# A tile of row sums moved behind the operands: token rows and operands 32 bytes lower in a Perceiver layer kernel

## Chip and metric

One core of a Trainium2 chip runs the whole program in a single launch. The metric is the device time in microseconds, the median of several runs. Lower is better.

## What is computed

One layer over 256 tokens of width 512, in three parts, each added to its input `x` after a layer norm. All weights and data are 32-bit floats.

```python
x = x + xattn(layernorm(x), ctx, ctx)   # 256 queries over 4096 context rows and the 256 tokens
x = x + attn(layernorm(x))              # 16 heads, latent queries of 192 and keys/values of 128, causal
x = x + ffn(layernorm(x))               # 32 experts, 8 chosen per token, and a shared one

def xattn(x, k_cache, v_cache):
    q, k_new, v_new = x @ wq.T, x @ wk.T, x @ wv.T
    scores = q @ concat(k_cache, k_new).T / sqrt(512)
    return softmax(scores) @ concat(v_cache, v_new) @ wo.T

def ffn(x):
    # routing by sigmoid(x @ router_w) + bias, top 8 of 32 within 4 of 8 groups
    return sum(w_e * (silu(x @ gate_e) * (x @ up_e)) @ down_e) \
         + (silu(x @ sw_gate) * (x @ sw_up)) @ sw_down
```

## The kernel before

Every matrix product is made from three: an operand is split into a high part (`..._hi`, rounded by ScalarE to the matmul's 32-bit format) and a rest (`..._lo`, by VectorE), and TensorE adds up hi x hi, hi x lo and lo x hi in one bank of PSUM. In a product one operand is stationary (loaded into the array by LDWEIGHTS, 128 columns wide) and the other moves through it (256 or 512 columns here). Weights stream through two slots of `raw`, are split into `w_hi` and `w_lo`, and are used once. The order of work on each engine is written out by hand; semaphores tie the engines together; all DMAs are issued by SyncE.

The stages, in order of time: the query and key projections (`project_q`, `project_t`; tokens `xt_hi`, `xt_lo` moving, weights stationary), the scores over eight groups of 512 context rows (`score_group`: weights tiles stationary, `q_hi`/`q_lo` moving), the scores of the 256 new keys (`k_hi`/`k_lo` stationary), the values (`project_values`), the context products (`times_first`, `times_context`, `times_last`, with `add_up` for row sums: `shares` stationary), `project_out`; the second attention in eight pairs of heads (`pair_step`, with `rope_queries`, `values_pair`, `out_pair`); then the experts. The two halves of the shared expert go first with tokens stationary and weights moving (`expert_rows`), the router next, and then 32 experts in a loop of `gate_up` (48 matmuls of 256 columns, L1013: `xt_hi`/`xt_lo` moving, `w_hi`/`w_lo` stationary) and `down` (12 matmuls of 512 columns, L443, L446 and L447: `h_hi`/`h_lo`, a part of `operands`, stationary, weights moving). TensorE's lines L443, L446 and L447 are the three matmuls of the helper `product`, L451, L454 and L455 those of `added`.

The order, with bytes per partition where it matters: `raw`, `w_hi`, `w_lo` (24,576 each), `smalls` (5,632), `first_rows` (5,120), `zero_r` (512), `xn` (4,096), the small tiles `var_eps`, `power`, `rstd`, `top_row`, `row_sum` (32 each once rounded), `weights` (272, rounded to 288), `xt_hi`, `xt_lo` (4,096 each), `rope_raw`, `tops`, `parts`, `rw_hi`, `rw_lo`, more small tiles, `rope_w`, `shares`, `apart` (224, used by nothing), `operands` (47,104) and `score_rows` (34,816). `operands` is one tile from which `op(at, ...)` cuts all operands of the attention parts and of the experts' hidden rows, by offsets counted in elements; `k_hi` starts at element 2064, 16 elements behind the end of `q_lo`.

`row_sum` is written and read once, by VectorE, in `total_rows` (L1461 and L1462): the sums of the exponentials of the first attention, two per partition.

Of the kernel before, what the change touches and what calls it, by code (L numbers as in the profile page):

```python
# [35 lines left out]
P = 128  # L36
# [76 lines left out]
def perceiver_layer(nc, x, small, wq, wk, wv, wo, ctx_t, ctx_n, w_qkv, w_rope, w_mla, w_exp, out):  # L113
    with ExitStack() as ctx:
        def sb(name, shape, dt=F32):
            return ctx.enter_context(nc.sbuf_tensor(name, shape, dt))
# [16 lines left out]
        power = sb("power", [P, 6])  # L133
        rstd = sb("rstd", [P, 6])
        top_row = sb("top_row", [P, 2])
        row_sum = sb("row_sum", [P, 2])
        weights = sb("weights", [P, 2, NE])
        xt_hi = sb("xt_hi", [P, NC, T], F32R)
        xt_lo = sb("xt_lo", [P, NC, T], F32R)
# [51 lines left out]

        score_rows = sb("score_rows", [P, 2 * KEYS])
        scores = score_rows[:, :].rearrange("p (h n) -> p h n", h=2)

        def by_keys(at, n):
# [1749 lines left out]
```

## Time and profile before

| | |
|---|---|
| time, median of 3 runs | 526.18 us (526.01 to 527.01) |
| profiled execution, its own time | 527.01 us |
| its span, first to last instruction | 525.2 us |
| TensorE busy | 514.4 us, 98% |
| VectorE busy | 402.3 us, 77% |
| ScalarE busy | 301.5 us, 57% |
| GpSimd busy | 29.5 us, 6% |
| DMA | 86.25 MB, 164 GB/s over the span |

The profiled execution is one of the three runs, the slowest. Its own time is 1.8 us above its span; those 1.8 us lie before the first and behind the last instruction. A matmul's record lasts longer than its share of the engine, since matmuls are pipelined; what one costs is the distance from its start to the start of the next.

### The profile page before, as it was taken

What the parts mean: (1) busy time and instruction counts of PE and PEld (TensorE: products, weight loads), DVE (VectorE), ACT (ScalarE), POOL (GpSimd) and SP (SyncE); (2) the same over time, 40 slices, a digit from 0 to 9 for tenths busy, and PEclk for the clock granted to TensorE, in tenths of its full rate; (3) what the DMA queues carried; (4) which work ended last, traced back from release to release, by engine and by line L of the source; (5) the groups of instructions that cost most, each with busy time, mean ns of one, the idle gap of its engine ahead of it and who ended that gap; (6) DMA issues with size and microseconds to landing.
All of it is one profiled execution on the core that took longest, in us unless ns stands there. A gap on an engine that the chain in (4) does not pass through costs nothing.

```text
span 525.2 us, 10261 instructions
## 1 busy us (share of the span) xinstructions
PE 514.4 (98%) x3798; PEld 477.3 (91%) x3798; DVE 402.3 (77%) x627; ACT 301.5 (57%) x437; POOL 29.5 (6%) x49
## 2 busy tenths in 40 slices
PE   9999999999889999989999999999999999999997
PEld 7999989999679989779989999999999999999997
DVE  6777688987798878776987777768677776768675
ACT  5655567763476766637546465554646465554631
POOL 1000000000641131010000000000000000000000
PEclk9999999999999999999999999999999999999999
DMA  8765634665312322606355646465554646465521
GB/s 296 284 218 182 197 124 123 204 183 152 104 37 77 118 108 90 209 33 241 121 183 179 203 157 228 143 228 161 199 188 171 206 159 226 147 219 168 192 70 40
DMA packets 19460, 86.25 MB, mean 164 GB/s; under 512 B 2160, under 2 KB 2416, under 8 KB 19312
## 3 DMA queue, kind: packets, MB, share of 16 engines
q1 hardware_dynamic: 19440, 85.99, 48.8%
q8 instruction: 12, 0.20, 0.2%
q14 instruction: 8, 0.07, 0.0%
HBM read 85.46 MB, written 0.52 MB: 164 GB/s over the span
## 4 chain that ended last, share of the span: by engine, by line
PE 81%; DVE 10%; ACT 4%; DMA 3%; issue 2%; SPq 0%; ACTq 0%; POOL 0%; DVEq 0%; POOLq 0%
PE bank L1013 32%; PE bank L443 12%; PE bank L446 11%; PE bank L447 11%; PE bank L451 3%; DVE w_lo L296 3%; PE bank L455 3%; PE bank L454 3%; DMA raw<-w_mla_dram 2%; PE bank L497 1%; DVE score_rows L1557 1%; ACT w_hi L291 1%; DMA raw<-w_exp_dram 1%; DVE score_rows L1411 1%; DVE operands L1416 1%
## 5 line engine op out<-in xcount | busy, mean ns | idle before, releaser
L291 ACT CAST w_hi<-raw 128x768 fp32r<-128x768 f32 (+3 forms) x158 | 159.4, 1040 | 97.6 <-PE bank L1013 83.5
L296 DVE TENSOR_TENSOR w_lo<-raw,w_hi 128x1280 fp32r<-128x1280 f32 (+3 forms) x156 | 183.1, 1211 | 14.2 <-ACT w_hi L291 13.1
L1013 PE MATMUL bank<-xt_hi,w_lo 128*128 128x256 f32 x512 | 107.4, 281 | 0.0
L1013 PE MATMUL bank<-xt_hi,w_hi 128*128 128x256 f32 x512 | 107.3, 281 | 0.0
L1013 PE MATMUL bank<-xt_lo,w_hi 128*128 128x256 f32 x512 | 107.2, 281 | 0.0
L1013 PEld LDWEIGHTS bank<-xt_hi,w_hi 128*128 128x128 f32 x512 | 82.5, 188 | 2.6
L1013 PEld LDWEIGHTS bank<-xt_lo,w_hi 128*128 128x128 f32 x512 | 81.3, 190 | 0.0
L1013 PEld LDWEIGHTS bank<-xt_hi,w_lo 128*128 128x128 f32 x512 | 80.7, 190 | 0.0
L443 PE MATMUL bank<-w_hi,operands 128*128 128x512 f32 (+1 forms) x194 | 75.7, 390 | 1.5 <-DVE operands L344 1.0
L446 PE MATMUL bank<-w_lo,operands 128*128 128x512 f32 (+1 forms) x194 | 74.0, 382 | 0.0
L447 PE MATMUL bank<-w_hi,operands 128*128 128x512 f32 (+1 forms) x194 | 73.7, 380 | 0.0
L1716 DVE SCALAR_TENSOR_TENSOR first_rows<-bank,weights,first_rows 128x512 f32<-128x512 f32 x66 | 49.2, 750 | 24.9 <-PE bank L447 24.8
L1728 DVE TENSOR_TENSOR operands<-score_rows,operands 128x512 fp32r<-128x512 f32 x32 | 22.1, 692 | 40.6 <-ACT operands L1311 40.6
L451 PE MATMUL bank<-operands,w_hi 128*128 128x256 f32 x160 | 45.1, 282 | 1.0 <-DVE operands L344 0.6
L454 PE MATMUL bank<-operands,w_hi 128*128 128x256 f32 x160 | 44.2, 277 | 0.0
L455 PE MATMUL bank<-operands,w_lo 128*128 128x256 f32 x160 | 44.2, 276 | 0.0
L447 PEld LDWEIGHTS bank<-w_hi,operands 128*128 128x128 f32 x194 | 36.4, 188 | 7.6
L443 PEld LDWEIGHTS bank<-w_hi,operands 128*128 128x128 f32 x194 | 36.5, 188 | 7.5 <-DVE operands L344 1.1
L319 ACT ACTIVATE operands<-bank 128x512 fp32r<-128x512 f32 (+1 forms) x59 | 32.3, 576 | 15.6 <-PE bank L447 9.5
L446 PEld LDWEIGHTS bank<-w_lo,operands 128*128 128x128 f32 x194 | 36.5, 188 | 5.1
L1305 ACT ACTIVATE score_rows<-bank 128x512 f32<-128x512 f32 x32 | 19.2, 599 | 37.0 <-PE bank L1013 37.0
L323 DVE TENSOR_TENSOR operands<-bank,operands 128x512 fp32r<-128x512 f32 (+1 forms) x59 | 36.9, 660 | 3.6 <-ACT operands L319 2.7
(202 smaller groups left out, 865.9 us busy)
## 6 DMA issues: line engine op xcount, KB each, us to landing
raw<-w_exp_dram SPq DMA_DIRECT2D x34, 896.0 KB, 4.8
raw<-w_exp_dram SPq DMA_DIRECT2D x34, 640.0 KB, 5.6
raw<-ctx_t_dram SPq DMA_DIRECT2D x16, 512.0 KB, 5.1
raw<-ctx_n_dram SPq DMA_DIRECT2D x16, 512.0 KB, 4.2
raw<-w_mla_dram SPq DMA_DIRECT2D x8, 512.0 KB, 3.5
raw<-w_mla_dram SPq DMA_DIRECT2D x8, 448.0 KB, 3.6
raw<-wq_dram SPq DMA_DIRECT2D x4, 256.0 KB, 5.1
raw<-wk_dram SPq DMA_DIRECT2D x2, 512.0 KB, 7.2
```

What stands on the lines that cost most here:

```text
L291: act.copy(w_hi[:, t.slot, at:at + n], raw[:, t.slot, at:at + n]).then_inc(hi_split[k], 1)
L296: eng.tensor_tensor(w_lo[:, t.slot, at:at + n], raw[:, t.slot, at:at + n], w_hi[:, t.slot, at:at + n].bitcast(F32), ALU.subtract) \
L319: act.activation(hi, bank[b][rows, at:at + n], ACT.Copy, scale=scale).then_inc(ev_hi, 1)
L323: dve.tensor_tensor(lo, bank[b][rows, at:at + n], hi.bitcast(F32), ALU.subtract) \
L443: ins = pe.matmul(o, a[0], b[0], start=start, stop=False)
L446: pe.matmul(o, a[0], b[1], start=False, stop=False)
L447: return pe.matmul(o, a[1], b[0], start=False, stop=stop)
L451: ins = pe.matmul(o, a[0], b[0], start=start, stop=False, skip_group_check=True)
L454: pe.matmul(o, a[0], b[1], start=False, stop=False, skip_group_check=True)
L455: return pe.matmul(o, a[1], b[0], start=False, stop=stop, skip_group_check=True)
L1013: return pe.matmul(bank[b + u][:, m * T:m * T + T], a[:, t.slot, at + m * P:at + m * P + P], x[:, c, :], start=c == 0 and a is w_hi and x ...
L1716: dve.scalar_tensor_tensor(out=res[:, h, :], in0=bank[b][:, :], scalar=w, in1=res[:, h, :], op0=ALU.mult, op1=ALU.add).then_inc(res_done, 1)
```

## The change

The declaration of `row_sum` goes from before `weights` to behind `score_rows`. So every tile from `weights` to `score_rows` starts 32 bytes lower in its partition, the two together with all that lie between them: the tokens, `rope_raw`, `tops`, `parts`, `rw_hi`, `rw_lo`, the small tiles, `rope_w`, `shares`, `apart`, `operands`. The tiles ahead of it (`raw`, `w_hi`, `w_lo`, `smalls`, `first_rows`, `zero_r`, `xn`) stay. No instruction changes but for the addresses in it.

```diff
         top_row = sb("top_row", [P, 2])
-        row_sum = sb("row_sum", [P, 2])
         weights = sb("weights", [P, 2, NE])
         xt_hi = sb("xt_hi", [P, NC, T], F32R)
...
         score_rows = sb("score_rows", [P, 2 * KEYS])
+        row_sum = sb("row_sum", [P, 2])
         scores = score_rows[:, :].rearrange("p (h n) -> p h n", h=2)
```

## Rows read from the trace of the kernel before

**Rows 1.** The page, busy time by engine; then the core's granted clock.
```profile
PE 514.4 (98%) x3798; PEld 477.3 (91%) x3798; DVE 402.3 (77%) x627; ACT 301.5 (57%) x437; POOL 29.5 (6%) x49
...
core 0: 525.2 us, clock 1.000
```

**Rows 2.** Chain of waits: shares; first and last pass of L1013 (start, length, us).
```profile
PE 81%; DVE 10%; ACT 4%; DMA 3%; issue 2%; SPq 0%; ACTq 0%; POOL 0%; DVEq 0%; POOLq 0%
...
267.19 5.65 PE bank L1013 x48
275.61 5.65 PE bank L1013 x48
...
511.37 5.66 PE bank L1013 x48
```

**Rows 3.** Timeline of PE, one pass of L1013 (start, length in us).
```profile
258.67 0.39 PE L1013 MATMUL bank<-xt_hi,w_hi 128*128 128x256 f32 x2
...
263.09 0.28 PE L1013 MATMUL bank<-xt_hi,w_hi 128*128 128x256 f32 x1
```

**Rows 4.** Timeline of PE in the scores loop.
```profile
36.04 0.28 PE L454 MATMUL bank<-operands,w_hi 128*128 128x256 f32 x1
...
45.90 0.28 PE L454 MATMUL bank<-operands,w_hi 128*128 128x256 f32 x1
```

**Rows 5.** Timeline of PE, one `down` and the start of the next pass.
```profile
407.40 0.40 PE L443 MATMUL bank<-w_hi,operands 128*128 128x512 f32 x1
...
410.17 0.40 PE L1013 MATMUL bank<-xt_hi,w_hi 128*128 128x256 f32 x2
```

**Rows 6.** Timeline of PE, the router.
```profile
244.56 0.28 PE L446 MATMUL bank<-xt_lo,rw_hi 128*32 128x256 f32 x1
...
245.88 0.38 PE L995 MATMUL bank<-first_rows,score_rows 128*128 128x128 f32 x2
```

**Rows 7.** Timeline of PE, scores of the new keys.
```profile
64.83 0.28 PE L451 MATMUL bank<-operands 128*128 128x256 f32 x1
...
65.96 0.28 PE L454 MATMUL bank<-operands 128*128 128x256 f32 x1
```

**Rows 8.** Timeline of PE, `add_up` and the matmul behind it.
```profile
113.62 0.40 PE L599 MATMUL bank<-operands,shares 128*128 128x512 f32 x1
113.86 0.40 PE L600 MATMUL bank<-operands,shares 128*128 128x512 f32 x1
114.10 0.28 PE L443 MATMUL bank<-operands,w_hi 128*128 128x256 f32 x1
```

**Rows 9.** Timeline of PE, `rope_queries`.
```profile
140.76 0.40 PE L446 MATMUL bank<-rope_w,operands 128*128 128x512 f32 x1
140.99 0.40 PE L447 MATMUL bank<-rope_w,operands 128*128 128x512 f32 x1
```

**Rows 10.** The tile `row_sum`: who writes and reads it (ns min/median/max).
```profile
L1461 DVE TENSOR_REDUCE row_sum<-bank x1: 424/424/424, 124.6 to 124.6; 128x2 f32<-128x256 f32 x1
L1462 DVE RECIPROCAL row_inv<-row_sum x1: 165/165/165, 125.0 to 125.0; 128x2 f32<-128x2 f32 x1
```

**Rows 11.** The tile `rope_raw`: its load and its first reader.
```profile
L1116 ACT CAST rope_w<-rope_raw x2: 1057/1057/1057, 21.5 to 22.5; 128x1024 fp32r<-128x1024 f32 x2
...
L411 SPq DMA_DIRECT2D rope_raw<-w_rope_dram x1: 738/738/738, 5.1 to 5.1; - x1
...
DMA to landing us min/median/max: 10.7/10.7/10.7
```

**Rows 12.** Timeline of PE, `expert_rows`.
```profile
238.82 0.28 PE L446 MATMUL bank<-w_lo,xt_hi 128*128 128x256 f32 x1
...
240.00 0.28 PE L447 MATMUL bank<-w_hi,xt_lo 128*128 128x256 f32 x1
```

**Rows 13.** Chain of waits between the scores and the context products.
```profile
71.11 0.43 DVE score_rows L1411
...
88.41 1.14 DVE operands L1416
```

**Rows 14.** Groups by line and form: busy us, mean ns, idle before.
```profile
L291 ACT CAST w_hi<-raw 128x1024 fp32r<-128x1024 f32 x80 | 83.1, 1050 | 89.7 <-PE bank L1013 83.5 <-PE bank L447 4.6 <-DMA raw<-ctx_t_dram 1.4
```

## Prediction, made before the changed kernel was run

> **What bounds the kernel now.** I read the page first: TensorE (PE) is busy 98% of the span [rows 1], and the granted clock is 1.000 throughout, the upper level of 2.4 GHz [rows 1]. Then the chain of waits: most of it runs over PE, and from 267 us to the end it is nothing but PE, pass after pass of `gate_up` (L1013) and `down` [rows 2]. So what a moved tile can change, it must change in the time of one matmul, or in the few stretches where VectorE (DVE) and ScalarE (ACT) set the end. Third, the timeline of single PE instructions. There, equal matmuls don't take equal time, and this is what the reader is to see:
>
> - One `gate_up` pass on the chain: 48 matmuls of 256 columns in 5.65 us, 117.7 ns each; there are 30 such rows, all alike, 8.42 us apart [rows 2].
> - The one pass that starts at 257.97 us has the same tiles and shapes, and takes 113.3 ns each (39 matmuls in 4.42 us) [rows 3].
> - The scores loop, `operands` moving and `w_hi`/`w_lo` stationary: 113.3 ns (87 in 9.86 us) [rows 4].
> - A `down`, 512 columns, `w_hi`/`w_lo` moving and `operands` stationary: 230.8 ns (12 in 2.77 us) [rows 5], where twice 113.3 would be 226.7.
> - The router, `xt_hi`/`xt_lo` moving and `rw_hi`/`rw_lo` stationary: 120 ns at 256 columns (11 in 1.32 us) [rows 6].
>
> No engine makes PE wait in any of these; the difference lies inside PE, in how it reads its two operands.
>
> **Where the tiles lie.** Tiles stand one behind the other in a partition, each rounded up to 32 bytes. By the sizes in the code `w_hi` and `w_lo` start on a multiple of 128 bytes, `xt_hi` 64,960 bytes behind `w_hi` and `operands` 104,896, so both 64 beyond a multiple of 128; all slices that PE reads start at multiples of 128 from there (but for `k_hi`/`k_lo`, which add 64). I call "distance" the start of the moving operand less that of the stationary one, modulo 128. The trace then gives: distance 64, either 113.3 or 117.7 ns at 256 columns [rows 2, 3, 4]; distance 64 again, in the scores of the new keys with `k_hi` shifted by its 64 bytes, 113 ns (10 in 1.13 us) [rows 7]; distance 0, 120 ns [rows 6]; distance 96 (`shares` lies at 96, its moving operand at 64), 240 ns at 512 columns, against 226.7 [rows 8]; distance 96 with `rope_w` at 32 moving, 230 ns [rows 9]. That is my reading: two read streams meet or miss each other by their relative place, 64 is the edge between missing and meeting (which is why the same code can run at both speeds), 0 and 96 lie on the meeting side. Distance 32, the last quarter, doesn't occur in a full-size product.
>
> **The change part by part.** Nothing is added or removed; no instruction, wait or queue order changes.
>
> 1. *`row_sum` itself.* One reduction writes it (424 ns) and one reciprocal reads it (165 ns) [rows 10]. Two elements per partition at another address: 0 (bounds 0 and a tenth of a microsecond, as DVE is on the path there).
>
> 2. *`rope_raw` lands 32 bytes lower.* Its DMA is issued at 5.1 us and lands 10.7 us later, at 15.8 us; its first reader starts at 21.5 us [rows 11]. The cover is 5.7 us of earlier work on ACT; a landing half as long again would still be hidden. Cost 0. No other load writes a moved tile.
>
> 3. *`gate_up`: distance 64 becomes 32.* If 32 is on the missing side, every pass runs as the one in [rows 3]: 30 passes x 48 x 4.4 ns = 6.3 us gained. The other end: it meets as the router's does, 120 ns, 30 x 48 x 2.3 ns = 3.3 us lost. I take the gain: 0 and 96 are the slow quarters and 64 is the edge, so 32 is what is left for the fast one.
>
> 4. *The products with 512 columns and weights moving: distance 64 becomes 96.* There are 34 `down` of 12, 24 in `project_values`, 24 in `project_out`, 96 in `out_pair`: 552. Now 230.8 ns [rows 5]. At distance 96 the trace has 240 [rows 8] and 230 [rows 9]; I take 235, so 552 x 4.2 ns = 2.3 us lost. Bounds: 226.7 for all (2.3 us gained) and 240 for all (5.1 us lost).
>
> 5. *`expert_rows`*, 96 matmuls of 256 columns, weights moving, also 64 to 96: 118 ns now (10 in 1.18 us) [rows 12], already at the slow value. Taken 0, bounds 0.4 us either way (113.3 to 122).
>
> 6. *Scores, context and the q/k projections*, 384 + 384 + 96 matmuls with `operands` or tokens moving: 64 becomes 32. They run at 113.3 [rows 4]; by step 3 they stay there: 0. Upper bound: all fall into 117.7, 864 x 4.4 = 3.8 us; of that about 0.4 us (two context groups) lies under the stretch from 71 to 89 us in which the chain runs over DVE and ACT [rows 13], so 3.4 us.
>
> 7. *Products of `operands` with `operands`, of `shares` and of `rope_w`*: both sides move by 32, the distance stays: 0.
>
> 8. *A start off the 64-byte grid.* 256 columns at 2.4 GHz would be 106.7 ns and are 113.3, 512 would be 213.3 and are 226.7 at best: the surplus grows with the columns, about 0.41 ns per 64 bytes. If it is paid per 64-byte piece, a row of 1,024 bytes that starts 32 bytes into one touches 17 pieces in place of 16: 0.41 ns x 2,400 (`gate_up` and step 6) = 1.0 us. Bounds 0 and 1.0, taken 0.5.
>
> 9. *ACT and DVE on shifted tiles.* The one copy that now writes a tile 32 bytes off (`rope_w`) takes 1057 ns [rows 11], the same copy with no such shift 1050 on average [rows 14]: 0.7%. The path has ACT 4% and DVE 10% of the span [rows 2], 73 us; 0.7% of all of it is 0.5 us. Taken 0.2, bounds 0 and 0.5.
>
> Sum: -6.3 + 2.3 + 0.5 + 0.2 = -3.3 us. The profiled execution took 527.0 us for its span of 525.2; from its own time that gives 523.7. It lay 0.8 us above the median of 526.2, so for a median I say 523.0.
>
> **Rivals.**
>
> *Slower: distance 32 meets too.* The place is the set of 864 products of step 6, which now run free. If 32 behaves as the slow passes do, `gate_up` stays at 117.7, these fall to it (+3.4), the wide products lose 2.3, steps 8 and 9 take 0.7: +6.4 us, 532.6. If 32 is as bad as the router's 120, it is 3.3 more in `gate_up` and 1.8 more in step 6, some 537.5. It decides from the point where `gate_up` doesn't fall below 115.6 ns, for then its gain no longer pays the other 3.0 us. For it: 32 and 96 are both half of 64, nothing in the trace shows the two to differ, and step 6 has more to lose than to gain. Against it: 30 passes already sit at a slow value, and the only slow rows of full size with an odd 32 are of the other sign.
>
> *No change: the place doesn't matter.* The two speeds at distance 64 could be a state that one wait sets and later ones keep: the pass of [rows 3] shares every address pattern with its slow neighbours. Then the time stays at 526.2. The Trainium skill says so outright (TensorE: Matmul & The Clock Gate, "Step-by-step: what each phase is for"): the array has two independent SBUF read ports, and loading the next weights takes nothing from the running matmul. By that rule the whole sum is 0 and the time 526.2; the rows speak against it so far as the router's 120 ns and the new keys' 113 ns [rows 6, 7] are the same width on the same engine with nothing waited for. Rival and forecast also meet here if the gain of step 3 halves.
>
> *A larger gain.* The wide products lose their surplus too, 226.7 each: -6.3 - 2.3 + 0.7 = -7.9 us, 518.3. Against it stand the 240 ns of [rows 8].
>
> **How the numbers follow.** The forecast (521.5 to 524.9) has 0.40, the larger gain 0.06, no change 0.14, slower 0.40. The forecast and the slower rival are nearly even, since the quarter that decides is one no row shows; I name the forecast because the seen quarters leave it as the free one. About 0.2%, or 1.05 us, is what a measurement of this kernel can tell from no change (three runs spread over 1.0 us). Faster by more than that: 0.46; within: 0.14; slower: 0.40. The range of 8 in 10 takes in the forecast, no change and the milder slower case and leaves out the far ends: 519 to 533. The forecast's own range is 521 to 525.
>
> **What the changed kernel's profile would show.** Right: `gate_up` passes of about 5.44 to 5.5 us on the chain, a `down` of about 2.8 us, so a pitch near 8.25 in place of 8.42; scores still 113 ns; the router unchanged at 120 and the new keys at 113. Wrong if `gate_up` keeps 5.65 us or more, or if the scores rise to 118. If the pitch is unchanged and so is everything else, place is not what sets the two speeds. DVE and ACT means should stay within 1%.

## The result: 532.0 us, slower, where 523.0 was forecast

| | median | lowest to highest | runs |
|---|---|---|---|
| after | 532.01 us | 530.15 to 532.54 | 12 |
| before, beside it | 524.35 us | 519.29 to 527.84 | 12 |

The ratio after / before is 1.0162, 95% interval 1.0123 to 1.0201: slower, by 1.2 to 2.0%. The time lies in the range given (519 to 533) and on the other side of no change. The twelve runs of before fall into two groups, six from 519.3 to 522.7 us and six from 526.0 to 527.8. The three runs that the prediction started from (526.0 to 527.0) were all of the upper group, so the 526.2 it counted from was only one of two times that this kernel has. The twelve of the changed kernel lie within 2.4 us of each other.

The instructions and their order are the same on every engine. The page of the kernel after, span and busy time (profiled execution: 532.24 us):

```profile
span 530.4 us, 10261 instructions
...
PE 520.2 (98%) x3798; PEld 482.4 (91%) x3798; DVE 402.5 (76%) x627; ACT 301.3 (57%) x437; POOL 29.5 (6%) x49
...
core 0: 530.4 us, clock 1.000
```

Against [rows 1]: the granted clock is the same 1.000, VectorE and ScalarE are the same within 0.2 us, and TensorE is 5.8 us busier over the same 3798 matmuls. The chain of waits of the kernel after (shares, then first, second and last of the 30 passes of `gate_up` on the chain: start and length in us):

```profile
PE 87%; DVE 8%; ACT 3%; issue 1%; DMA 1%; ACTq 0%; DVEq 0%
...
270.11 5.70 PE bank L1013 x48
278.61 5.70 PE bank L1013 x48
...
516.42 5.70 PE bank L1013 x48
```

A pass takes 5.70 us, 118.7 ns per matmul, against 5.65 in [rows 2], and the pitch is (516.42 - 270.11) / 29 = 8.493 us against 8.420. The first of these passes starts 2.92 us later than in [rows 2]; 29 pitches add 2.1 us. That is 5.0 of the 5.2 us that the span grew. The PE timeline of the kernel after, scores, 90 matmuls from the first of these rows to the second:

```profile
36.03 0.28 PE L451 MATMUL bank<-operands,w_hi 128*128 128x256 f32 x1
...
46.71 0.28 PE L451 MATMUL bank<-operands,w_hi 128*128 128x256 f32 x1
```

118.7 ns each, against 113.3 in [rows 4]. The same timeline for one `down` of 12 and the pass behind it, `add_up`, the new keys (23 from first to last row) and the router (10 from first to last row):

```profile
411.54 0.40 PE L443 MATMUL bank<-w_hi,operands 128*128 128x512 f32 x1
...
414.34 0.40 PE L1013 MATMUL bank<-xt_hi,w_hi 128*128 128x256 f32 x2
...
109.85 0.39 PE L599 MATMUL bank<-operands,shares 128*128 128x512 f32 x1
110.08 0.39 PE L600 MATMUL bank<-operands,shares 128*128 128x512 f32 x1
...
66.65 0.28 PE L451 MATMUL bank<-operands 128*128 128x256 f32 x1
...
69.36 0.28 PE L455 MATMUL bank<-operands 128*128 128x256 f32 x1
...
247.48 0.28 PE L446 MATMUL bank<-xt_lo,rw_hi 128*32 128x256 f32 x1
...
248.63 0.28 PE L447 MATMUL bank<-xt_hi,rw_lo 128*32 128x256 f32 x1
```

`down` takes 233.3 ns a matmul (230.8 in [rows 5]). Of the three whose distance did not change, `add_up` takes 230 (240 in [rows 8]), the new keys 117.8 (113 in [rows 7]) and the router 115.0 (120 in [rows 6]). They moved all the same, in both directions; what of that is the change's doing is taken up under step 7.

The two tiles of the kernel after that steps 1 and 2 spoke of, `row_sum` and `rope_raw` (ns, shortest, median, longest; then starts):

```profile
L1461 DVE TENSOR_REDUCE row_sum<-bank x1: 425/425/425, 127.1 to 127.1; 128x2 f32<-128x256 f32 x1
L1462 DVE RECIPROCAL row_inv<-row_sum x1: 165/165/165, 127.6 to 127.6; 128x2 f32<-128x2 f32 x1
...
L1116 ACT CAST rope_w<-rope_raw x2: 1055/1058/1060, 21.5 to 22.5; 128x1024 fp32r<-128x1024 f32 x2
...
DMA to landing us min/median/max: 10.4/10.4/10.4
```

Nothing changed in them [rows 10, 11].

### The profile page after: what moved, and what is told of

Read it like the earlier page. It is cut to its first block, busy times and chain, and to the rows that moved or that the text cites. A ratio compares the mean times of both kernels' runs of the same rounds, so it can differ in the third digit from the quotient of the medians.

```text
span 530.4 us, 10261 instructions
## 1 busy us (share of the span) xinstructions
PE 520.2 (98%) x3798; PEld 482.4 (91%) x3798; DVE 402.5 (76%) x627; ACT 301.3 (57%) x437; POOL 29.5 (6%) x49
## 4 chain that ended last, share of the span: by engine, by line
PE 87%; DVE 8%; ACT 3%; issue 1%; DMA 1%; ACTq 0%; DVEq 0%
PE bank L1013 32%; PE bank L443 13%; PE bank L447 12%; PE bank L446 12%; PE bank L451 4%; PE bank L454 4%; PE bank L455 4%; DVE w_lo L296 2%; PE bank L792 1%; PE bank L812 1%; DVE score_rows L1411 1%; DVE operands L1416 1%; PE bank L773 1%; ACT w_hi L291 1%; DMA first_rows<-x_dram 1%
## 5 line engine op out<-in xcount | busy, mean ns | idle before, releaser
L1013 PE MATMUL bank<-xt_hi,w_lo 128*128 128x256 f32 x512 | 107.6, 281 | 0.0
L1013 PE MATMUL bank<-xt_hi,w_hi 128*128 128x256 f32 x512 | 107.5, 281 | 0.0
L1013 PE MATMUL bank<-xt_lo,w_hi 128*128 128x256 f32 x512 | 107.5, 281 | 0.0
L1013 PEld LDWEIGHTS bank<-xt_hi,w_hi 128*128 128x128 f32 x512 | 82.8, 188 | 2.7
L1013 PEld LDWEIGHTS bank<-xt_hi,w_lo 128*128 128x128 f32 x512 | 81.0, 189 | 0.0
L1013 PEld LDWEIGHTS bank<-xt_lo,w_hi 128*128 128x128 f32 x512 | 80.8, 188 | 0.0
L451 PE MATMUL bank<-operands,w_hi 128*128 128x256 f32 x160 | 45.7, 286 | 0.7 <-DVE operands L344 0.6
L454 PE MATMUL bank<-operands,w_hi 128*128 128x256 f32 x160 | 44.9, 281 | 0.0
```

The costliest lines, as they stand in the source:

```text
L451: ins = pe.matmul(o, a[0], b[0], start=start, stop=False, skip_group_check=True)
L454: pe.matmul(o, a[0], b[1], start=False, stop=False, skip_group_check=True)
L1013: return pe.matmul(bank[b + u][:, m * T:m * T + T], a[:, t.slot, at + m * P:at + m * P + P], x[:, c, :], start=c == 0 and a is w_hi and x ...
```

## The experiments

The theory after the result: the spacing of matmuls is set by the relative place of moving and stationary operand. The rivals: a start off the 64-byte grid costs something wherever it is (step 8 of the prediction made large); `row_sum` in its new place costs something itself; place does not matter and the speeds are states alone. Each kernel below is the kernel before with the one edit shown. "Distance" is from here on modulo 256, since the experiments show that 128 is too short: before it is 192 for `gate_up`, the scores, the context and the projections, after it is 160. Means of the scores over the whole loop are worked out from the starts in the PE timelines as above.

### Only the token rows 32 bytes lower

```diff
-        row_sum = sb("row_sum", [P, 2])
         weights = sb("weights", [P, 2, NE])
         xt_hi = sb("xt_hi", [P, NC, T], F32R)
         xt_lo = sb("xt_lo", [P, NC, T], F32R)
+        row_sum = sb("row_sum", [P, 2])
```

> Only the tokens (weights, xt_hi, xt_lo) go 32 bytes lower; operands stay. Grid theory (a row that TensorE reads from 32 bytes off a 64-byte step costs about 5 ns at 256 columns, whatever the other operand does): gate_up near 119 ns in every run, the q and k projections 118, the scores stay at 113.3 ns: 528 to 529 us, and no run near 520. Distance theory (only the start of the moving operand less that of the stationary one counts): the same for this run, as the distance of tokens and weights becomes 32. Edge theory (gate_up falls into a slow or a fast state by chance of what ran before): gate_up may still run at 113.3 ns in some runs, 520 to 528 us.

528.59 us (527.75 to 529.26), ratio 1.0129 (1.0098 to 1.0159). Its chain of waits:

```profile
267.49 5.69 PE bank L1013 x48
...
512.25 5.70 PE bank L1013 x48
```

and its PE timeline in the scores (96 matmuls from row to row):

```profile
35.91 0.28 PE L451 MATMUL bank<-operands,w_hi 128*128 128x256 f32 x1
...
46.78 0.28 PE L451 MATMUL bank<-operands,w_hi 128*128 128x256 f32 x1
```

`gate_up`, whose tokens moved, is at 118.7 ns; the scores, whose operands did not, stay at 113.2.

### Only the operands 32 bytes lower

```diff
-        apart = sb("apart", [P, 56])
+        apart = sb("apart", [P, 48])
```

> Only operands and score_rows go 32 bytes lower (apart is 192 bytes instead of 224); the tokens stay. Grid and distance theories: the scores and context products at 118 ns instead of 113.3 (about 3 us of loss), down near 232.5 ns instead of 230.8 (0.7 us), gate_up as before, so that the two speeds of its passes stay: some runs near 523, some near 530 us. Edge theory: down is what sets the state of the next gate_up, so gate_up may now sit in one state in all runs.

525.07 us (524.60 to 527.02), ratio 1.0072 (1.0046 to 1.0099). The chain of waits:

```profile
269.45 5.46 PE bank L1013 x48
...
509.17 5.47 PE bank L1013 x48
```

and the PE timeline in the scores (93 matmuls):

```profile
35.85 0.28 PE L451 MATMUL bank<-operands,w_hi 128*128 128x256 f32 x1
...
46.88 0.28 PE L451 MATMUL bank<-operands,w_hi 128*128 128x256 f32 x1
```

The mirror image: the scores are slow, (46.88 - 35.85) / 93 = 118.6 ns, and `gate_up` is at 114.0, faster even than in [rows 2]. The two halves cost 6.9 and 3.4 us against the runs of before beside them (528.59 and 525.07 less 521.68); the sum, 10.3, is near the 11.1 that the whole change costs against the lower group of before (532.0 less 520.9, the mean of its six runs). The expectation that `gate_up`, left at its place, would show both its speeds, with some runs near 530 us, was not met: none of the six is above 527.0. Of the fifteen runs of before beside them only one (527.0) is of the upper group, so this doesn't show that the new place of the operands holds `gate_up` at its fast speed.

### Everything 32 bytes higher, all distances kept

```diff
+        first_pad = sb("first_pad", [P, 8])
         raw = sb("raw", [P, 2, SLOT])
```

> A tile of 32 bytes ahead of all others: every tile goes 32 bytes up, every distance between two operands is that of the kernel before. Distance theory: nothing changes, scores 113.3 ns, gate_up 113.3 or 117.7 by run, 519 to 528 us. Grid theory: all rows that TensorE reads start 32 bytes off a 64-byte step, so scores near 118, gate_up near 119 ns, 530 us or more in every run.

522.36 us (519.90 to 526.96), ratio 1.0017 (0.9979 to 1.0055): no change. Lines are one higher here and in the later kernels that add a line. The chain of waits:

```profile
268.45 5.47 PE bank L1014 x48
...
506.64 5.47 PE bank L1014 x48
```

and the PE timeline, new keys (23 matmuls from first to last row):

```profile
66.65 0.28 PE L452 MATMUL bank<-operands 128*128 128x256 f32 x1
...
69.36 0.28 PE L456 MATMUL bank<-operands 128*128 128x256 f32 x1
```

Every tile starts 32 bytes further on than before, and so in the other half of its 64 bytes, and the time is that of before: the grid is out. In this execution the scores and the new keys ran at 117.8 ns and `gate_up` at 114.0, in that of before it was the other way round. So at the distance of before either stage has two speeds, and a run may have either in each.

### `row_sum` behind `score_rows`, and nothing else moved

```diff
-        row_sum = sb("row_sum", [P, 2])
+        first_pad = sb("first_pad", [P, 8])
...
         score_rows = sb("score_rows", [P, 2 * KEYS])
+        row_sum = sb("row_sum", [P, 2])
```

> row_sum stays behind score_rows, and 32 bytes of padding take its old place, so that every operand is back at its address of before. Relative place sets the time: as before, 519 to 528 us, scores and gate_up 113.3 or 117.7 ns, ratio within 0.996 to 1.004. If the place of row_sum itself costs anything: 530 to 532 us with unchanged matmuls.

520.43 us (519.51 to 528.54, ten runs), ratio 0.9979 (0.9934 to 1.0023): no change. The changed kernel plus 32 bytes of padding is the kernel before again. The profiled execution (519.51 us) has both stages at their fast speed. Its chain of waits:

```profile
265.88 5.46 PE bank L1014 x48
...
504.06 5.47 PE bank L1014 x48
```

and its scores (96 matmuls):

```profile
35.99 0.28 PE L452 MATMUL bank<-operands,w_hi 128*128 128x256 f32 x1
...
46.87 0.28 PE L452 MATMUL bank<-operands,w_hi 128*128 128x256 f32 x1
```

This is the best partner for the kernel after. The first pass starts 4.23 us earlier than there (265.88 against 270.11), and the pitch is (504.06 - 265.88) / 29 = 8.213 us against 8.493, 8.1 us over 29 of them: 12.4 of the 12.7 us between the two spans (517.7 and 530.4).

### Other distances

Eight kernels move tokens and operands by other amounts, two of these the tokens alone. Padding in front of `weights` raises them, small tiles taken away there lower them.

64 lower (distance 128):

```diff
-        top_row = sb("top_row", [P, 2])
-        row_sum = sb("row_sum", [P, 2])
...
         score_rows = sb("score_rows", [P, 2 * KEYS])
+        top_row = sb("top_row", [P, 2])
+        row_sum = sb("row_sum", [P, 2])
```

> Two small tiles go behind operands, so tokens and operands go 64 bytes lower, on a multiple of 128 as the weights are. Distance theory (distance 0 is slow, as the router's 120 ns): scores and gate_up at 118 to 120 ns, 530 to 537 us. Grid theory: no row is off a 64-byte step, scores at 113.3 ns and gate_up at 113.3 or 117.7 ns, 519 to 528 us.

32 higher (distance 224); for 128, 256, 64 and 96 higher the 8 is 32, 64, 16 and 24:

```diff
+        first_pad = sb("first_pad", [P, 8])
         weights = sb("weights", [P, 2, NE])
```

> Tokens and operands 32 bytes up, so moving tokens and operands stand 96 from the weights (and the wide products with weights moving at 32). Distance theory as the first runs leave it (64 has a fast and a slow state, 0 and 32 have the slow one alone): if 64 is a narrow place with slow ground on both sides, gate_up and scores at 118 to 120 ns, 530 to 534 us. If 64 is the edge of a fast side that reaches from 64 to 96, gate_up and scores at 113.3 to 114 ns in every run, 517 to 521 us, without the slow state.

128 higher (distance 64, which is 192 again if 128 is the period):

> Tokens and operands 128 bytes up. If the distance counts modulo 128: as the kernel before in all stages, gate_up at 113.3 or 117.7 ns by run, 519 to 528 us. If it counts modulo 256 or more: some other speed, 118 ns or more in the scores and gate_up, 530 us.

Tokens alone 16 higher (208), and 16 lower (176). In the first the tiles between the tokens and `apart` go up by 32, in the second `row_sum` goes behind `score_rows` and all else stays:

```diff
-        xt_hi = sb("xt_hi", [P, NC, T], F32R)
-        xt_lo = sb("xt_lo", [P, NC, T], F32R)
+        tokens = sb("tokens", [P, 2 * NC * T + 8], F32R)
+        xt_hi = tokens[:, 4:4 + NC * T].rearrange("p (c t) -> p c t", c=NC)
+        xt_lo = tokens[:, 4 + NC * T:4 + 2 * NC * T].rearrange("p (c t) -> p c t", c=NC)
...
-        apart = sb("apart", [P, 56])
+        apart = sb("apart", [P, 48])
```

> Tokens alone 16 bytes up (distance 80 to the weights; rope_w and shares go 32 up beside it). Narrow-place theory: gate_up loses its fast state, 118 ns in every run, 527 to 529 us. Edge theory: gate_up keeps the fast state or gets it in every run, 113.3 to 114 ns, 519 to 522 us.

> Tokens alone 16 bytes down (distance 48 to the weights). Distance 32 is slow in every run (118.7 ns). If the loss begins right beside 64: 118 ns in every run, 527 to 529 us. If it begins between 32 and 48: gate_up at 113.3 or 117.7 ns by run, 519 to 528 us.

256 higher (192 again if 256 is the period):

> Token rows and operands 256 bytes up against the weights. If what counts is the relative place modulo 256 (192 as before): 519 to 528 us, ratio within 0.996 to 1.004, gate_up 113.3 or 117.7 ns, scores likewise. If the period is longer than 256 bytes, or only the one place of before is free: 530 to 533 us, gate_up 117.8 to 118.7.

64 higher (distance 0), and 96 higher (32):

> Token rows and operands 64 bytes up: 0 modulo 256 from the weights, not tried so far. If 192 modulo 256 is the only free place: 530 to 533 us, gate_up and scores 118 to 120 ns. If there is a second one: under 525 us, gate_up 113.3.

> Token rows and operands 96 bytes up: 32 modulo 256 from the weights, not tried so far. If 192 modulo 256 is the only free place: 529 to 533 us, gate_up and scores 118 to 120 ns. If there is a second one: under 525 us, gate_up 113.3.

One pass from the chain of waits of each, in the order 128 (64 lower):

```profile
270.76 5.70 PE bank L1013 x48
```

224 (32 higher):

```profile
269.80 5.68 PE bank L1014 x48
```

64 (128 higher):

```profile
268.99 5.65 PE bank L1014 x48
```

208 (tokens 16 higher):

```profile
267.74 5.73 PE bank L1014 x48
```

176 (tokens 16 lower):

```profile
266.67 5.72 PE bank L1014 x48
```

0 (64 higher):

```profile
271.39 5.75 PE bank L1014 x48
```

32 (96 higher):

```profile
269.58 5.60 PE bank L1014 x48
```

With the kernels above, by distance (`gate_up` is the length of a pass on the chain over 48, the scores are the mean from the starts of the PE timeline):

| distance | kernel | `gate_up`, ns | scores, ns | time, us | ratio, 95% |
|---|---|---|---|---|---|
| 192 | before, profiled | 117.7 | 113.3 | 519 to 530, two groups | |
| 192 | all 32 higher | 114.0 | 117.8 | 522.36 | 0.998 to 1.006 |
| 192 | `row_sum` alone | 114.0 | 113.3 | 520.43 | 0.993 to 1.002 |
| 192 | 256 higher | 117.9 | 113.9 (117.8, then 113.3) | 522.03 | 0.993 to 1.004 |
| 160 | after | 118.7 | 118.7 | 532.01 | 1.012 to 1.020 |
| 128 | 64 lower | 118.7 | 118.7 | 533.06 | 1.018 to 1.024 |
| 224 | 32 higher | 118.3 | 118.3 | 531.47 | 1.011 to 1.026 |
| 64 | 128 higher | 117.7 | 117.8 | 530.24 | 1.009 to 1.024 |
| 0 | 64 higher | 119.8 | 120.0 | 534.24 | 1.014 to 1.030 |
| 32 | 96 higher | 116.7 | 117.8 | 528.95 | 1.003 to 1.020 |
| 208 / 192 | tokens 16 higher | 119.4 | 113.4 | 529.30 | 1.007 to 1.021 |
| 176 / 192 | tokens 16 lower | 119.2 | 113.4 | 529.04 | 1.008 to 1.023 |

Of the eight other distances none shows 113 to 114 ns in `gate_up` or the scores; 192 shows it in at least one of the two in every profiled execution. Sixteen bytes to either side lose it as well, as the narrow-place theory of the expectations had it; but these tokens also start 16 bytes off the 32-byte steps at which all other tiles start, and no kernel moved everything by 16, so a cost of such a start is not ruled out there. Distances that lie 128 apart differ in `gate_up` (160 and 32: 118.7 and 116.7 ns; 128 and 0: 118.7 and 119.8), and moving by 256 gives the two speeds of 192 again, so of the periods that are powers of two 256 is left. The kernels that moved the tokens by 16 keep their scores at 113.4: each product goes by its own two operands.

`expert_rows` has the same tiles in the other roles, weights moving and tokens stationary. Its distance is therefore 64 where that of `gate_up` is 192, and the other way round. At 192 (the kernel 128 higher) it takes 113.6 ns, at 32, 128, 0 and 224 it takes 116.9, 118.5, 119.8 and 118.2 (means from the starts), all within 0.4 ns of `gate_up` at the same distance: moving less stationary is what counts, in either role. It isn't the whole of it, as the scores at 32 take 1.1 ns more than `gate_up` there. At 64, however, it too shows the fast speed. In the kernel before, the first 24 of its 96 matmuls have it and the rest run at 118 [rows 12]. The PE timeline, 22 matmuls from row to row:

```profile
231.79 0.28 PE L446 MATMUL bank<-w_lo,xt_hi 128*128 128x256 f32 x1
...
234.29 0.28 PE L447 MATMUL bank<-w_hi,xt_lo 128*128 128x256 f32 x1
```

That is 113.6 ns. So 64 can be fast as well, though `gate_up` and the scores were slow there in the one profiled execution and the four runs (529.7 to 530.9 us) at that distance. Why is open.

### What sets the two speeds at 192

No kernel was made for this; the executions at hand show where the speed changes. In the kernel before [rows 3], and 256 higher, the pass that starts near 257 us runs at 113.3 ns and the thirty behind it at 117.7 to 117.9. Between the two TensorE waits once, for `operands` (in brackets, us idle and what ended it). The PE timeline of the kernel before:

```profile
264.18 0.50 PE L443 MATMUL bank<-w_hi,operands 128*128 128x512 f32 x1 [0.58 <-DVE operands L1728]
```

and of the one 256 higher, with a row from its chain of waits, where the passes then take 5.66 us:

```profile
263.21 0.50 PE L444 MATMUL bank<-w_hi,operands 128*128 128x512 f32 x1 [0.61 <-DVE operands L1729]
...
266.22 5.66 PE bank L1014 x48
```

It is the last wait of TensorE in that execution. In `row_sum` alone the same wait stands at 262.86 us, with 0.58 us, and there the passes behind it are fast. The scores of the kernel 256 higher change the other way, from 117.8 ns to 113.3, and again at a wait:

```profile
26.34 0.38 PE L452 MATMUL bank<-operands,w_hi 128*128 128x256 f32 x1 [0.18 <-DVE w_lo L297]
```

With everything 32 higher, `expert_rows` goes from 118 to 113 ns at 238.4 us with no wait there, behind four short transposes. So the speed can change at a wait or where other products come between, and in the passes of `gate_up` it was kept for 240 us. The total follows `gate_up`: the four profiled executions at this distance took 519.5 and 522.2 us with it fast and 526.1 and 527.0 with it slow, which is where the two groups of before lie. What makes it fall one way or the other in a run is open, and no kernel was tried that would hold it at the fast side. None of the kernels run beats the kernel before; three cannot be told from it, those with the distance of 192.

## Why the prediction was wrong

**Step 3 failed.** "If 32 is on the missing side": it is on the meeting side. (Its distance 32 modulo 128 is 160 modulo 256.) Forecast -6.3 us; measured against the profiled execution of before, 30 x 0.05 = +1.5 us, and against `row_sum` alone, whose passes are fast, 30 x (5.70 - 5.47) = +6.9 us. The reasoning "64 is the edge, 0 and 96 are slow, so 32 is what is left for the fast one" supposed that one of the neighbours of the edge had to be free. The table shows that 192 is, for `gate_up` and the scores, no edge between a slow side and a fast one but a single place with slow neighbours on both sides. The modulus was half of the true one as well, though a modulus of 256 alone would not have put 160 right. Of the rows that the step took for slow quarters, the router's 120 ns was no measure of its distance: `row_sum` alone has it at 114.5 at the same addresses.

**Step 6 failed with it.** Taken 0; the scores went from 113.3 to 118.7, 384 x 5.4 = 2.1 us, the context (means 114.8 and 117.5 over its 384) 1.0, the projections (113.6 and 118.7 over 96) 0.5: 3.6 us of TensorE's time, near the upper bound that the step gave, 3.8 (3.4 on the path).

**Step 4** had the sign and too large a size: 2.5 ns per `down` for the 4.2 taken, 408 x 2.5 = 1.0 us, and with the values, `project_out` and `out_pair` (means 4.3, 5.1 and 2.4 ns higher) about 1.5 for the 2.3 us. **Step 5**, `expert_rows`, taken 0: 116.7 to 119.8 ns on average, 96 x 3.1 = +0.3 us, within its bound of 0.4.

**Steps 1 and 2**, 0: shown by `row_sum` alone, and by the rows of the two tiles. **Step 8**, 0.5 for a start off the grid: 0, since with everything 32 bytes higher a pass of `gate_up` takes 5.47 us as in `row_sum` alone, where 0.41 ns a matmul would have added 0.02 us. **Step 9**, 0.2 for ScalarE and VectorE: their busy times moved by 0.2 us in opposite directions, 0.

**Step 7** missed in kind: the products whose distance did not change were to stay. The new keys rose to 117.8, the router fell from 120 to 115 and `add_up` from 240 to 230. The new keys (distance 192 in each kernel) show 113 to 114 or 117.8 in the executions here, and the router (0 and 128 in turn, as its weights lie 128 bytes apart) 120, 117.5 or 115 even among the kernels at the addresses of before: these are states. `add_up` takes 237 to 239 in the kernels that leave the operands at 192 and `shares` in its place before them, and 230 to 235 in the others, so its fall, some 0.1 us over its 18 matmuls, may be an effect of the change. Over all of them the sum is near 0.

**The sum against the span.** 1.5 + 1.5 + 0.3 + 3.6 is 6.9 us; the span grew by 5.2. The rest lies ahead of 267 us, where only 2.9 us arrive on the chain: its share of TensorE rises from 81 to 87% and that of VectorE and ScalarE falls from 14 to 11% [rows 2]. Slower matmuls there use up time in which TensorE would have waited. The PE timelines of the two kernels show it: five of its waits, before and after, went from 0.40 to 0.15 us (scores), 0.49 to 0.18 (context), 0.21 to none (`pair_step`), 0.41 to 0.27 (`expert_rows`) and 0.58 to 0.39 (the first `down` of the loop), 1.1 us in all. Another 0.4 us lies at the start, which differs from execution to execution: the first projection begins at 9.20 us against 9.64, and in `row_sum` alone, with the addresses of before, at 8.99.

**The slower rival came true.** It had 0.40, the mechanism (32 meets too) and the time, 532.6 for 532.0. (Its harsher case adds up to 537.7, not 537.5.) That the time came so near is in part luck, as its arithmetic was right only against the upper group of before: its gate, "`gate_up` doesn't fall below 115.6 ns", took 117.7 for the normal speed. That [rows 3] shows a pass at 113.3 at the same addresses was read as a hint about the other distances. It meant that the kernel before often runs this way: 12 of 19 runs in the last comparison are at 520.0 to 522.7 us, 7 at 525.9 to 529.6. So most of the loss is not a new slow speed (118.7 ns for 117.7) but a fast one (113.3) no longer to be had.

**The rival of no change** had the Trainium skill behind it (TensorE: Matmul & The Clock Gate, "Step-by-step: what each phase is for": two independent SBUF read ports, loading the next weights takes nothing from the running matmul). Half of the rival holds: at one distance the two speeds are a state that can change at a wait and is then kept. The other half does not: with the same instructions and waits, moving one operand by 32 bytes takes the scores or `gate_up` from 113 or 114 ns to 118.7. By that rule, as the prediction read it, the time would have stayed at 526.2; the measurement decides, and it was 532.0. Which part of the chip the two operands share is not shown by any run here.

## What to carry to other kernels

Where TensorE is the bound, the addresses of a product's two operands are part of its tuning: an unrelated small tile ahead of them can cost 2%. After a change of layout compare the spacing of equal matmuls; if it rose everywhere, try padding that restores the old relative place before looking for anything else. And where equal matmuls run at two speeds in one profile, take more runs of the kernel before as the base, since both totals may occur.

## What the runs showed of the hardware

- A 256-column matmul behind another takes 113.3 to 120.0 ns at the same granted clock of 1.000, by where its two operands lie to each other. In `gate_up` and the scores only start of moving less start of stationary = 192 modulo 256 bytes, of nine distances, gave 113 to 114; `expert_rows` had it at 192 and, in part of its matmuls, at 64.
- At 192 a second speed of 117.7 occurs. Whichever of the two `gate_up` had was kept for all 30 passes, 240 us, in each profiled execution.
- The products with 512 columns and weights moving differ less: the matmuls of `down` take 229 to 233.3 ns each over all kernels.
